# Two-layer gated cross-attention with experts on Trainium2: row order of the stacked query and key parts

**Profile.** How to read it: one execution, slowest core, us unless ns; L and a number is a source line. 1 busy time by engine, 2 the same in 40 slices (tenths; PEclk the granted TensorE clock), 3 DMA queues, 4 the chain that set the end, 5 groups by cost and what they waited for, 6 DMA issues and landing times.

```text
span 583.3 us, 11468 instructions
## 1 busy us (share of the span) xinstructions
PE 502.8 (86%) x4068; PEld 437.6 (75%) x4068; DVE 357.2 (61%) x867; ACT 356.8 (61%) x730; POOL 282.6 (48%) x357
## 2 busy tenths in 40 slices
PE   2898998999979996626987499999999999998987
PEld 2898998989979986614746357878796977776787
DVE  3686586547555766366255755775767676864455
ACT  4769667675648664221453376868868595757633
POOL 3344374542556353772451764847658283313224
PEclk9999999999989997866899758999999999999979
DMA  7272014084364644674687315232130503001000
GB/s 222 90 235 64 2 38 127 10 262 145 101 184 148 192 155 117 189 235 145 195 256 194 90 58 145 56 105 63 50 99 14 153 1 130 19 3 38 19 1 37
DMA packets 39452, 63.99 MB, mean 110 GB/s; under 512 B 6242, under 2 KB 19556, under 8 KB 39396
## 3 DMA queue, kind: packets, MB, share of 16 engines
q1 hardware_dynamic: 37860, 59.08, 33.4%
q0 software_dynamic: 1536, 4.20, 2.4%
HBM read 33.76 MB, written 12.45 MB: 79 GB/s over the span
## 4 chain that ended last, share of the span: by engine, by line
PE 49%; DVE 14%; ACT 12%; issue 10%; POOL 8%; DMA 5%; SPq 2%; another core or an unknown queue 0%; POOLq 0%; DVEq 0%; ACTq 0%
PE psum L337 10%; PE psum L339 9%; PE psum L338 9%; PE psum L459 4%; PE psum L526 3%; PE psum L344 3%; ACT PT L1262 3%; PE psum L495 3%; DVE mpad L1954 3%; DMA xs<-slots_d 3%; PE psum L514 2%; DVE xall L2022 2%; POOL wA L2461 2%; PE psum L469 1%; PE psum L451 1%
## 5 line engine op out<-in xcount | busy, mean ns | idle before, releaser
L1954 DVE TENSOR_REDUCE mpad<-psum 128x4 f32<-128x1024 f32 x64 | 78.3, 1223 | 36.7 <-PE psum L495 29.6
L2461 POOL TENSOR_TENSOR wA<-stage,wA 128x512 fp32r<-128x512 f32 x32 | 41.4, 1292 | 81.6 <-ACT wA L1306 80.2
L1262 ACT ACTIVATE PT<-psum 128x1024 f32<-128x1024 f32 x64 | 65.3, 1020 | 11.2 <-PE psum L514 10.2
L2022 DVE SCALAR_TENSOR_TENSOR xall<-psum,gat,xall 128x256 f32<-128x256 f32 x112 | 47.2, 477 | 16.0 <-PE psum L339 14.8
L495 PE MATMUL psum<-st 48*128 48x256 f32 x256 | 33.8, 345 | 25.6 <-DVE mpad L1954 21.1
L495 PEld LDWEIGHTS psum<-st 48*128 48x128 f32 x256 | 21.1, 202 | 36.6 <-DVE mpad L1954 25.9
L459 PE MATMUL psum<-wt,xsT 128*128 128x256 f32 x148 | 41.6, 408 | 2.4 <-ACT xsT L1223 2.2
L2411 POOL TENSOR_SCALAR nm<-mv 128x2 f32<-128x2 f32 x32 | 7.8, 243 | 71.8 <-DVE mv L1744 70.2
L1297 ACT ACTIVATE stage<-psum 128x512 f32<-128x512 f32 x32 | 19.1, 597 | 36.9 <-PE psum L339 34.3
L337 PE MATMUL psum<-wB,wA 128*128 128x256 f32 x128 | 39.9, 312 | 0.5 <-DVE xall L2022 0.5
L1888 DVE TENSOR_TENSOR ys<-psum,wt 128x256 f32<-128x256 f32 x37 | 15.6, 422 | 39.9 <-PE psum L459 34.2
(11 more groups left out here) (260 smaller groups left out, 1838.7 us busy)
## 6 DMA issues: line engine op xcount, KB each, us to landing
wt<-exp_d SPq DMA_DIRECT2D x37, 384.0 KB, 3.8
st<-parts SPq DMA_DIRECT2D x96, 128.0 KB
stage<-mats_d SPq DMA_DIRECT2D x21, 256.0 KB, 3.7
xs<-slots_d SPq DMA_DIRECT2D x37, 128.0 KB, 3.3
y_d<-ys SPq DMA_DIRECT2D x37, 128.0 KB
cx<-ctx_d SPq DMA_DIRECT2D x16, 256.0 KB, 3.2
qr<-qp SPq DMA_DIRECT2D x32, 128.0 KB
slots_d<-ys SPq DMA_DIRECT2D x2, 1664.0 KB, 9.7
```

Of the source, the lines that this page charges most:

```text
L1262: e.activation(PT[:, i:i + 2, :, :].rearrange("p a k n -> p (a k n)"), ps2("ST", b, j).rearrange("p a n -> p (a n)"), ACT.Exp, scale=0.25) ...
L1954: e.tensor_reduce(mpad[:, :, 0:16].rearrange("p t (o a) -> p t o a", a=8)[:, :, :, j], ps2("max", b, j).rearrange("p o (t n) -> p t o n", ...
L2022: e.scalar_tensor_tensor(out=xall[:, b, t, :], in0=ps("dn", b, x)[:, t * 256:(t + 1) * 256], scalar=gat[:, b % 2, t, x:x + 1], in1=xall[:, ...
L2461: e.tensor_tensor(hlo[:, i, :], stage[:, n % 4, :], hh[:, i, :].bitcast(F32), ALU.subtract).then_inc(h_lo, 1)
```

**Timings so far.**

| what | value |
|---|---|
| median of the runs | 580.74 us |
| time of the profiled execution | 584.58 us |
| its span in the profile | 583.3 us |
| mean granted TensorE clock | 0.936 of full speed |
| PE busy | 502.8 us (86%) |
| PEld busy | 437.6 us (75%) |
| DVE busy | 357.2 us (61%) |
| ACT busy | 356.8 us (61%) |
| POOL busy | 282.6 us (48%) |
| share of 16 DMA engines, queue of SyncE | 33.4%, 59.08 MB in 37860 packets |
| chain that ended last | PE 49%, DVE 14%, ACT 12%, issue 10%, POOL 8%, DMA 5%, SPq 2% |

**Reference program.**

```python
q = q * cos + rotate_half(q) * sin          # 16 heads of 16 dims
k = k * cos + rotate_half(k) * sin
attn = jnp.einsum('bhqd,bhkd->bhqk', q, k) * scale
attn_w = jax.nn.softmax(attn, axis=-1)
out = jnp.einsum('bhqk,bhkd->bhqd', attn_w, v)
```

**Change tried.** The rows of a pair lie together.

Before, row j of pair c stood at partition 64 o + c + 3 j, so that the three pairs were interleaved. After, it stands at 64 o + 16 c + j. Both operands (i = 0 for queries, i = 1 for keys) get the same order, so the sum over 48 rows has the same terms. The sources, the sizes, the number and order of the copies and the matmuls are as before.

```diff
                 for i, order in enumerate([(0, 1, 0), (0, 0, 1)]):
                     for c, p in enumerate(order):
                         for o in range(2):
-                            e.dma_start(st_[b % 2][64 * o + c:64 * o + 48:3, i, :, :].bitcast(F32),
+                            e.dma_start(st_[b % 2][64 * o + 16 * c:64 * o + 16 * c + 16, i, :, :].bitcast(F32),
                                         parts[p][64 * o:64 * o + 64, i, :, :].bitcast(F32)).then_inc(d_stack, 16)
```

**After the run.** The edit cost 1.2% of the run time.

The changed kernel takes 589.84 us against 581.12 us before (medians of four runs each). The ratio is 1.0124, with a 95% interval of 1.0082 to 1.0166: slower by about 1.2%. Ratios here are estimated from the undisturbed runs of both kernels, so they are not exactly those of the medians beside them. The profiled execution took 589.84 us, its span is 588.6 us (583.3 us before), and the granted TensorE clock is 0.93 (0.936 before). Every engine has as many instructions in the same order, with nearly the same busy times.

The account below looks back on a forecast made before the run. The prediction held that TensorE's work stays and that it does not wait for the late copies, only 1.7 us for the first batch's. With equal landing times the sum was 0, giving 581 us, range 577 to 587.

Parts of the forecast that it names:

- my likeliest case: Copies late in the kernel: both layouts take the same time to land, the sum is 0 and the time 581 us.
- The bound, a landing slower by a third: Stack copies: an estimated 3.3 us on 10 us, fitting a later batch's 7 us slack; 4 us at the first batch.
- The rival named for the other side: First batches: neighbouring partitions take writes more slowly, copies land 4 us later each, about 588 us; one chance in ten.
- its sum: Whole kernel: the forecast's net change in time, 0 with both layouts landing equally fast, giving 581 us.
- the later batches have slack: Later batches: copies land by about 427 us, their matmuls start at 434.20, leaving about 7 us of slack.
- the first batch: TensorE's only wait for these copies, 1.7 us; a landing slower by a third adds 4 us, some of it passed on.

**Why the prediction was wrong.**

- **It forecast no change (581 us, 577 to 587); the kernel became 1.0 to 1.2% slower (588.60 and 589.84 us in two comparisons).** The main cause: a copy whose sixteen target rows lie next to one another is slower to land than one whose rows lie three apart. Twelve such copies by themselves took 14.54 us against 9.82 us. In the first three batches of the third attention that reaches the end of the kernel: with only these three changed it took 586.64 us against 583.04 us (ratio 1.0057, 95% interval 1.0017 to 1.0097), with only the other five changed it was not slower.
- **The step that failed: "my likeliest case is that both layouts take the same time to land".** It had been taken from nothing but the equal sizes and counts. In the later batches of the kernel the rate fell from 204 to 125 GB/s, with the DMA engines busy throughout instead of for 0.60 of the time. The later batches of the profile of before showed only that the queue was limited by its issue (a copy every 0.64 us, 7.68 us for twelve); they could not show how much room there was under that limit for these targets.
- **The bound, a landing slower by a third, was too small for the copies by themselves:** they took 1.48 times as long (14.54 / 9.82). In a later batch of the kernel it was about right, some 13 us from first issue to landing in place of 10.
- **The rival named for the other side was the right one**, neighbouring rows taking writes more slowly and the first batches pushing the stage behind them, with 588 us; one chance in ten was too little. That its 588 us is so near is in part luck: 4 us for each batch do not add up to it in any sum that was given, and only batch 0's late copies were themselves waited for. The prediction had beside it what the Trainium skill, "SBUF — State Buffer", section "Door 1: The DMA port swizzle", says: a transfer's rate depends on how many ports its partitions reach. By its table sixteen neighbours reach four ports, and it gives about 109 GB/s for four. By that rule the targets of the change are the slow ones, and the runs agree: twelve copies of 128 KB with rows together in one half, with no other work beside them, moved at 105 GB/s from first issue to last landing. In the middle of that stretch it was 123 GB/s, above the table's figure. The prediction treated the rule as unproved here and kept its sum at zero.
- **Right: the later batches have slack.** With the rows of batches 3 to 7 together and those of 0 to 2 apart the kernel took 581.75 us against 583.04 us (ratio 0.9989, 0.9948 to 1.0031). The stage from batch 3's copies to batch 7's is 132 us in five of seven profiles and 132.6 and 133.0 us in two, without an order by layout. The slack of about 7 us between the landing of a later batch's copies and their first matmul shrank to about 4 us, as a landing slower by some 3 us leaves it. One matmul of these batches waited 1.05 us for the maxima behind the slow copies, which changed nothing at the end.
- **Half right: the first batch.** Were the landing slower by a third, its copies were to come 4 us later. TensorE's wait for them grew from 1.7 to 5.1 us in the first pair of traces (6.1 us in another profile of the change), and 16.5 to 17.2 us passed from first copy to first matmul in place of 12.1 us. But only about 2.1 us of the 3.4 to 4.4 us more of waiting reached the next batch, and with batch 0 alone changed the kernel took 584.71 us, ratio 1.0027 (0.9995 to 1.0060).
- **Missed: batches 1 and 2.** Alone changed, they gave 586.88 us against 581.57 us, ratio 1.0075 (1.0041 to 1.0110). There TensorE waited only 0.8 us for the large copies, but its matmuls waited 4.63 us for the small copies of batch 0's maxima, queued behind the copies of batch 1. In the four profiles with the rows of batch 1 together this wait took 1.6 to 4.6 us, in the three with them apart at most 0.23 us. The prediction looked only at who waits for the stack copies, not at who waits for what follows them in the queue.

What stays open: the stretch from batch 0's first copies to batch 1's is 2.1 us longer with the rows of batch 0 together (means of seven profiles), the next one 1.6 us longer with those of batch 1 together. That is 3.7 us of the 7 us between the medians (588.60 - 581.57). The stretch behind batch 2's copies is 1.6 us longer too, but it goes with the granted clock rather than with the layout, so a cost of batch 2 is not shown; single profiles scatter by as much.

Nor was it separated how much of the cost comes by way of the clock. From batch 0 to batch 1 the granted clock is 0.66 to 0.72 with the rows of batch 0 apart and 0.59 to 0.64 with them together. It is not a lower clock while the copies land that makes the difference: in the five microseconds from the fourth to the ninth after the first copy, TensorE, busy throughout, ran at the lower level, 1.2 GHz, in the changed kernel, and just so in the kernel with the rows of batches 0 to 2 apart, which is not slower; in a second profile of the changed kernel the granted clock there was 0.67. The lines show the changed kernel, the kernel with batches 0 to 2 apart, and the changed kernel again while TensorE stands idle with the DMA engines full. The columns are busy us by engine, the granted clock, the DMA share and GB/s:

```profile
241.00:246.00 5.00, 5.00 (x26) 5.00 (x25) 2.60 (x11) 0.60 (x1) 3.72 (x4) 0.50 1.06 152
```

```profile
239.81:244.81 5.00, 5.00 (x26) 5.00 (x25) 2.59 (x11) 0.60 (x1) 3.63 (x4) 0.50 1.01 234
```

```profile
251.00:253.00 2.00, 0.00 (x0) 0.00 (x0) 0.00 (x0) 0.00 (x0) 1.43 (x2) 1.00 1.00 162
```

The first two lines show one thing more: in the first batch, beside the other transfers of that stage, the DMA engines were full before the change already. In that window there was none of the room that the later batches showed, and the rate fell from 234 to 152 GB/s. That fits a cost that arises there and not in the later batches, but the other transfers of that stage were never taken away, so their part in it is argued and not shown.

**What to carry to other kernels.**

When a change moves only where transfers write, ask first which target rows each single copy reaches, and time the copies by themselves; equal bytes, counts and issue times say nothing about landing. A queue that is limited by its issue (here 204 GB/s with the DMA engines busy for 0.60 of the time) hides a faster or slower landing, until the landing becomes slower than the issue. Look at that share in the stage with the least slack, and not only where it is easy to read: here it was 1.01 in the first batch. Then look for the small transfers queued behind the large ones: here the late copies cost nothing measurable in the later batches (ratio 0.9989, 0.9948 to 1.0031), and the 1% came from the first three.

**What the runs showed of the hardware.**

The block times here are of twelve copies of 128 KB each, with no other work beside them. Step 3 means that the sixteen target rows of a copy lie three apart, as before the change.

- Alternating the copies between the lower and the upper 64 rows helped little when each copy's rows lay together: 14.54 us against 15.03 us with all in the lower half. With step 3 it did help: 9.82 against 12.44 us, and the rate rose from 154 to 204 GB/s, where the issue limits it.
- Step 2 (9.52 us), step 4 (9.33 us) and step 8 (9.95 us) are alike, while step 3 in one half is not (12.44 us). All three ran at the limit of the issue, with DMA shares of 0.58 to 0.62, so whether a wider spread would land faster still is not shown. By the port table of the Trainium skill, "SBUF — State Buffer", section "Door 1: The DMA port swizzle", steps 2, 4 and 8 put two rows of a copy on a port and step 3 up to three; that step 3 is the slowest agrees. The sum over the copies, which is less even for step 3 too, was not separated from it.

```profile
63.00:69.00 6.00, 0.00 (x0) 0.00 (x0) 1.00 0.62 206
73.00:79.00 6.00, 0.00 (x0) 0.00 (x0) 1.00 0.59 202
83.00:89.00 6.00, 0.00 (x0) 0.00 (x0) 1.00 0.58 195
```

- The time to issue a copy did not depend on the target rows (median 598 ns in both kernels).
